# Four-layer graph network: attention tables in elements, one side scatter fewer per group, and scatters and a division moved

**Profiler page.** One profiled execution on the slowest core, in us unless ns is written; L12 is line 12 of the kernel. 1 busy time (PEld: TensorE's weight loads), 2 busy tenths in 40 slices (PEclk: granted clock), 3 DMA queues, 4 the chain that ended last, 5 costly groups with the idle time before them and its releaser, 6 DMA issues. The chain is left out here.

```text
span 9068.7 us, 123548 instructions
## 1 busy us (share of the span) xinstructions
PE 4697.6 (52%) x20876; PEld 3508.6 (39%) x20877; DVE 4011.0 (44%) x13532; ACT 1857.8 (20%) x5323; POOL 6476.7 (71%) x6615
## 2 busy tenths in 40 slices
PE   0000046555555556796666663455555555465556
PEld 0000035444444444443444443344444444354444
DVE  7786045555411112434777774222222222355555
ACT  0000000000100001122666662000000000155555
POOL 2777777777677776676777775777777777477774
PEclk9999986887777777897888886677777777755556
DMA  1001045555333334234444442333343333533334
GB/s 51 2 2 39 2 125 155 154 154 144 116 107 104 104 103 105 75 139 152 115 115 114 116 109 67 96 104 104 104 104 104 104 104 104 138 80 80 78 80 93
DMA packets 446765, 895.37 MB, mean 99 GB/s; under 512 B 148470, under 2 KB 265076, under 8 KB 439540
## 3 DMA queue, kind: packets, MB, share of 16 engines
q0 software_dynamic: 276352, 607.67, 26.1%
q1 hardware_dynamic: 169972, 282.76, 9.4%
HBM read 767.63 MB, written 108.83 MB: 97 GB/s over the span
## 5 line engine op out<-in xcount | busy, mean ns | idle before, releaser
L573 POOL DMA_INDIRECT g_rows<-h,g_idx x1664 | 1613.9, 970 | 539.2 <-issue 505.6
L573 POOL DMA_INDIRECT l2d_rows<-support,l2d_idx x1664 | 1595.8, 959 | 514.8 <-issue 506.2
L647 PE MATMUL l2d_part<-l2d_rows,l2d_hot 128*128 128x256 f32 x3328 | 1213.3, 544 | 908.8 <-DMA l2d_rows<-support,l2d_idx 905.9
L647 PE MATMUL g_part<-g_rows,g_hot 128*128 128x257 f32 (+1 forms) x3328 | 1197.9, 538 | 907.5 <-DMA g_rows<-h,g_idx 901.6
L647 PEld LDWEIGHTS l2d_part<-l2d_rows,l2d_hot 128*128 128x128 f32 x3328 | 928.6, 286 | 1193.9 <-issue 990.9
L647 PEld LDWEIGHTS g_part<-g_rows,g_hot 128*128 128x128 f32 x3328 | 916.0, 282 | 1157.4 <-issue 958.1
L217 POOL DMA_INDIRECT rec_dst<-so_rec_ring,so_addr_ring x781 | 779.4, 998 | 385.7 <-issue 240.2
L1110 POOL DMA_INDIRECT k_x<-l_rows,l1a_idx x832 | 850.7, 1022 | 280.0 <-issue 233.4
L1110 POOL DMA_INDIRECT k_x<-l_rows,l3a_idx x832 | 809.2, 973 | 331.8 <-issue 235.9
L1247 PE MATMUL l1a_part<-k_x,l1a_hot 128*128 128x264 f32 x1664 | 638.2, 507 | 436.4 <-ACTq L1158 326.2
L1247 PE MATMUL l3a_part<-k_x,l3a_hot 128*128 128x130 f32 x1664 | 567.4, 482 | 388.9 <-DVEq L1443 190.9
(11 more groups left out here) (428 smaller groups left out, 8080.9 us busy)
## 6 DMA issues: line engine op xcount, KB each, us to landing
g_keyrow<-edge_keys SPq DMA_DIRECT2D x104, 512.0 KB, 4.1
l_rows<-l1p_out SPq DMA_DIRECT2D x49, 1056.0 KB
g_rows<-h,g_idx POOLq DMA_INDIRECT x1664, 2.8
l1a_local_row<-edge_locals SPq DMA_DIRECT2D x52, 512.0 KB
l2d_rows<-support,l2d_idx POOLq DMA_INDIRECT x1664, 2.7
l3a_local_row<-edge_locals SPq DMA_DIRECT2D x52, 512.0 KB
k_x<-l_rows,l1a_idx POOLq DMA_INDIRECT x832
k_x<-l_rows,l3a_idx POOLq DMA_INDIRECT x832
```

What stands on the lines that cost most here:

```text
L573: pool.indirect_dma_start(out=rows[:, j, u, 0:width], out_offset=None, in_=table, in_offset=bass.IndirectOffsetOnAxis(ap=idx[:, j, u:u + 1 ...
L647: nc.tensor.matmul(flat(part[:, bass.ds((buckets[u] + n * NB) % RUNS, 1), 0:cols]), hot[:, j, u, :], rows[:, j, u, 0:cols], start=False, s ...
```

**Starting point.**

| | us |
|---|---|
| median of 3 runs | 9084.28 |
| lowest to highest | 9073.94 to 9090.14 |
| the profiled execution | 9070.5 |
| its span | 9068.7 |
| GpSimd (POOL) busy | 6476.7 (71%) |
| TensorE (PE) busy | 4697.6 (52%) |
| VectorE (DVE) busy | 4011.0 (44%) |
| ScalarE (ACT) busy | 1857.8 (20%) |

**Task.**

```python
def _L1_gnn_ref(x, W, attn_src, attn_dst, edge_index, edge_type):
    h_all = jnp.einsum('nf,rof->rno', x, W).reshape(r, n, h, d)
    src, dst = (edge_index[0], edge_index[1])
    h_src = h_all[edge_type, src]
    h_dst = h_all[edge_type, dst]
    scores = jnp.einsum('ehd,hd->eh', h_src, attn_src) + jnp.einsum('ehd,hd->eh', h_dst, attn_dst)
    scores = jnp.where(scores > 0, scores, NEG_SLOPE * scores)
    amax = jnp.maximum(jax.ops.segment_max(scores, dst, num_segments=n), 0.0)
    w = jnp.exp(scores - amax[dst])
    denom = jax.ops.segment_sum(w, dst, num_segments=n) + 1e-12
    w = w / denom[dst]
    msg = h_src * w[..., None]
    out = jax.ops.segment_sum(msg, dst, num_segments=n)
    return out.reshape(n, h * d)
...
h = jnp.maximum(_layernorm(x, axis=-1), 0.0)
x = x + _L0_gnn_ref(h, ..., edge_index)
h = jnp.maximum(_layernorm(x, axis=-1), 0.0)
x = x + _L1_gnn_ref(h, ..., edge_index, edge_type_8)
h = jnp.maximum(_layernorm(x, axis=-1), 0.0)
x = x + _L2_gnn_ref(h, edge_index, edge_type_11, ...)
h = jnp.maximum(_layernorm(x, axis=-1), 0.0)
x = x + _L3_gnn_ref(h, src, dst, ...)
```

**Modification.** Four things. (1) The packed table holds PSUM and SBUF places in elements instead of bank and bucket numbers, and is split in two: `walk` for TensorE and VectorE, `leave` for ScalarE, so that unpacking needs no multiplication by a row or bank length. (2) `SHARE` goes from 2 to 1: one scatter per group instead of two in `l1a`. (3) The 52 scatters come elsewhere: 44 behind the last gather of `l1a`, 10 behind that of `g0`, 8 behind that of `g1`, and `l1d` has 28 instead of 38. (4) In `l1d` the division runs before the wait for x. The bucket tables of the two orders also share one buffer, on partitions 0 and 32.

```diff
-SHARE = 2
-ASIDE = {"e0": 26, "s0p": 100, "s1p": 100, "l1x": 8, "l1f": 10, "l1p": 316, "l1d": 38, "l2p": 70, "l3f": 6, "l3w": 4}
+SHARE = 1
+ASIDE = {"e0": 26, "s0p": 100, "s1p": 100, "l1x": 8, "l1f": 10, "l1p": 316, "l1a": 44, "l1d": 28, "l2p": 70, "l3f": 6, "l3w": 4, "g0": 10, "g1": 8}
 BANKS = 2
-EMPTY = 64
-BANK = 256
-NEED = 512
+WORDS = 512
+NEED = 4 * WORDS
+FROM = 1 << 14
...
                         nc.vector.tensor_scalar(order.walk[:, :], of, BANKS - 1, None, ALU.bitwise_and)
+                        nc.vector.tensor_scalar(order.leave[:, :], of, float(ACCW), None, ALU.mult)
                         dve.drain()
-                        nc.vector.scalar_tensor_tensor(out=order.walk[:, :], in0=order.walk[:, :], scalar=float(EMPTY), in1=of,
+                        nc.vector.tensor_scalar(whence[:, :], order.walk[:, :], float(WORDS), None, ALU.mult)
+                        dve.drain()
+                        nc.vector.scalar_tensor_tensor(out=order.leave[:, :], in0=whence[:, :], scalar=float(FROM), in1=order.leave[:, :],
                                                        op0=ALU.mult, op1=ALU.add)
                         dve.drain()
-                        nc.vector.tensor_scalar(rest[:, :], order.walk[:, :], -1.0, float(EMPTY * BANKS + NB), ALU.mult, ALU.add)
+                        nc.vector.tensor_scalar(order.walk[:, :], order.leave[:, :], -1.0, float(BANKS * WORDS * FROM + NB * ACCW),
+                                                ALU.mult, ALU.add)
...
-                        nc.vector.tensor_tensor(rest[:, :], rest[:, :], goes_on[:, :], ALU.mult)
+                        nc.vector.tensor_tensor(order.walk[:, :], order.walk[:, :], goes_on[:, :], ALU.mult)
...
+        bring_records, scatter = scatter_part(c, box, ASIDE.get(tag, 0))
...
+                bring_records(sp)
...
+                scatter(pool)
 
...
+
+
+def within(nc, value, high):
+    return nc.s_assert_within(value, 0, high, skip_runtime_bounds_check_because="made within these bounds by the sort")
+
+
+def leave_of(nc, engine, order, tile, n):
+
+    return table_of(nc, engine, order.leave, tile, n, BANKS * WORDS * FROM + NB * ACCW)
 
...
                 def empty(k, u0, n):
-                    what = walk_of(nc, mybir.EngineType.Activation, order, k * GA + u0, n)
+                    what = leave_of(nc, mybir.EngineType.Activation, order, k * GA + u0, n)
                     for u in range(n):
-                        bank = flat(part[:, bass.ds(within((what[u] // EMPTY) % (BANK // EMPTY), BANKS), 1), 0:cols])
-                        row = flat(sums[:, bass.ds(within(what[u] % EMPTY, NB), 1), 0:cols])
+                        bank = flat(part)[:, bass.ds(within(nc, what[u] // FROM, BANKS * WORDS), cols)]
+                        row = flat(sums)[:, bass.ds(within(nc, what[u] % FROM, NB * ACCW), cols)]
                         act.wait_ge(summed, k * GA + (ring * GA + u0 + u + 1))
                         nc.scalar.copy(row, bank)
                         act.drain()
@@ -1244,7 +1255,7 @@
...
                         pe.wait_ge(emptied, (walk[u - u0] // NEED & 1023) + 1)
-                        nc.tensor.matmul(flat(part[:, bass.ds((walk[u - u0] // BANK) % BANKS, 1), 0:cols]), hot[j % 3][:, u, :],
+                        nc.tensor.matmul(flat(part)[:, bass.ds(within(nc, walk[u - u0] % NEED, (BANKS - 1) * WORDS), cols)], hot[j % 3][:, u, :],
                                          rows[:, slot * GA + u, :], start=False, stop=True,
                                          skip_group_check=True).then_inc(summed, 1)
...
-                    a = flat(part[:, bass.ds((walk // BANK) % BANKS, 1), 0:cols]).rearrange("p (h c) -> p h c", h=H)
+                    a = flat(part)[:, bass.ds(within(nc, walk % NEED, (BANKS - 1) * WORDS), cols)].rearrange("p (h c) -> p h c", h=H)
                     nc.vector.tensor_tensor(a, a, shrink[:, :].rearrange("p (h o) -> p h o", o=1).broadcast_to([P, H, C]), ALU.mult)
...
             def _(dve):
+                if before:
+                    before(dve)
                 if loads:
                     dve.wait_ge(loaded, 16 * len(loads))
                 body(dve)
...
             for hd in range(H1):
                 nc.vector.tensor_tensor(m[:, :, hd, 0:D1], m[:, :, hd, 0:D1], over_columns(rden[:, :, hd], D1), ALU.mult)
             dve.drain()
+
+        def add(dve):
             for hd in range(H1):
                 part = x[:, :, hd * D1:(hd + 1) * D1]
-                nc.vector.tensor_tensor(part, part, m[:, :, hd, 0:D1], ALU.add)
-
-        on_vector(nc, "l1d", c, [(x, c.x_d.rearrange("(b p) d -> p b d", p=P))], divide)
+                nc.vector.tensor_tensor(part, part, acc[:, :, hd * C1:hd * C1 + D1], ALU.add)
+
+        on_vector(nc, "l1d", c, [(x, c.x_d.rearrange("(b p) d -> p b d", p=P))], add, before=divide)
 
```

More of the change, by code:

```diff
@@ L365, in tile_buckets @@
                     nc.vector.memset(order.ends[:, NB - 1:NB], (k + 1) * T + 1)
-                    nc.vector.tensor_scalar(order.tile_bucket[:, 0:T // 2], ps_bk[0:1, :], float(NB - 1), None, ALU.min)
-                    nc.vector.tensor_scalar(order.tile_bucket[:, T // 2:T], ps_bk2[0:1, :], float(NB - 1), None, ALU.min)
+                    nc.vector.tensor_scalar(order.tile_bucket[:, 0:T // 2], ps_bk[order.lane:order.lane + 1, :], float(NB - 1), None, ALU.min)
+                    nc.vector.tensor_scalar(order.tile_bucket[:, T // 2:T], ps_bk2[order.lane:order.lane + 1, :], float(NB - 1), None, ALU.min)
                     if order.follows is not None:
@@ L380, in tile_buckets @@
                         of = order.tile_bucket[:, 0:T]
-                        goes_on, rest = after[0:1, :].bitcast(I32), spread[0:1, :].bitcast(I32)
+                        goes_on, whence = after[0:1, :].bitcast(I32), spread[0:1, :].bitcast(I32)
                         nc.vector.memset(goes_on[:, T - 1:T], 0)
@@ L384, in tile_buckets @@
                         nc.vector.tensor_scalar(order.walk[:, :], of, BANKS - 1, None, ALU.bitwise_and)
+                        nc.vector.tensor_scalar(order.leave[:, :], of, float(ACCW), None, ALU.mult)
                         dve.drain()
-                        nc.vector.scalar_tensor_tensor(out=order.walk[:, :], in0=order.walk[:, :], scalar=float(EMPTY), in1=of,
+                        nc.vector.tensor_scalar(whence[:, :], order.walk[:, :], float(WORDS), None, ALU.mult)
+                        dve.drain()
+                        nc.vector.scalar_tensor_tensor(out=order.leave[:, :], in0=whence[:, :], scalar=float(FROM), in1=order.leave[:, :],
                                                        op0=ALU.mult, op1=ALU.add)
                         dve.drain()
-                        nc.vector.tensor_scalar(rest[:, :], order.walk[:, :], -1.0, float(EMPTY * BANKS + NB), ALU.mult, ALU.add)
+                        nc.vector.tensor_scalar(order.walk[:, :], order.leave[:, :], -1.0, float(BANKS * WORDS * FROM + NB * ACCW),
+                                                ALU.mult, ALU.add)
                         dve.drain()
-                        nc.vector.tensor_tensor(rest[:, :], rest[:, :], goes_on[:, :], ALU.mult)
+                        nc.vector.tensor_tensor(order.walk[:, :], order.walk[:, :], goes_on[:, :], ALU.mult)
                         dve.drain()
[L393 to L398, removed]
+                        nc.vector.tensor_tensor(order.leave[:, :], order.leave[:, :], order.walk[:, :], ALU.add)
                         dve.drain()
@@ L401, in tile_buckets @@
                             nc.vector.scalar_tensor_tensor(out=order.walk[:, at:at + T // 2], in0=need[:, :], scalar=float(NEED),
-                                                           in1=rest[:, at:at + T // 2], op0=ALU.mult, op1=ALU.add)
+                                                           in1=whence[:, at:at + T // 2], op0=ALU.mult, op1=ALU.add)
                 place(0, rec)
@@ L1144, in fade @@
                     nc.scalar.activation(shrink[:, :], fall[:, :], ACT.Exp).then_inc(shrunk, 1)
-                def within(value, high):
-                    return nc.s_assert_within(value, 0, high, skip_runtime_bounds_check_because="made within these bounds by the sort")
                 def empty(k, u0, n):
-                    what = walk_of(nc, mybir.EngineType.Activation, order, k * GA + u0, n)
+                    what = leave_of(nc, mybir.EngineType.Activation, order, k * GA + u0, n)
                     for u in range(n):
-                        bank = flat(part[:, bass.ds(within((what[u] // EMPTY) % (BANK // EMPTY), BANKS), 1), 0:cols])
-                        row = flat(sums[:, bass.ds(within(what[u] % EMPTY, NB), 1), 0:cols])
+                        bank = flat(part)[:, bass.ds(within(nc, what[u] // FROM, BANKS * WORDS), cols)]
+                        row = flat(sums)[:, bass.ds(within(nc, what[u] % FROM, NB * ACCW), cols)]
                         act.wait_ge(summed, k * GA + (ring * GA + u0 + u + 1))
```

(9 more changed lines are left out.)

**After the run.** Change in run time: -0.87%.

| | before | after |
|---|---|---|
| median, us | 9084.6 | 9003.85 |
| lowest to highest | 9073.94 to 9090.14 | 9001.07 to 9008.31 |
| ratio, 95% interval | | 0.9913, 0.9896 to 0.993 |
| span of the profiled execution | 9068.7 | 9006.5 |

The median is 80.8 us shorter. The profiled executions differ by 62.2 us, and it is these that the traces account for: the profiled execution of the kernel before lies 14 us under its median, that of the changed kernel 4.5 us above, so 18.6 us of the difference of the medians are in no trace.

What follows compares the result with a forecast made beforehand. The prediction took GpSimd and the equally full ScalarE to bound layer 1's attention, where the change mostly acts. Its terms, -80 + 8 - 12 + 12 - 20 = -92 us, gave 8992 us, range 8930 to 9050 us.

Steps and rivals of the forecast that it cites:

- the prediction's central step: In layer 1's attention GpSimd (1.36 us a gather) and ScalarE (1.33 us a tile) are about equally full; both must get shorter.
- ScalarE's addresses: Addresses in elements drop multiplications from the 0.50 us gap before each ScalarE copy out: 0.1 us, 1.6 us a group.
- The loop: Layer 1's attention: 52 scatters of 1.3 us leave GpSimd (68 us), some 15 us of its 46.6 us idle freed: -80 us.
- Behind the loop: After layer 1's last gather, 44 scatters need 57 us where GpSimd idles 59.6 us before the next stage's records: +8 us.
- Division: Layer 1's division runs under the reload of x, and 28 scatters replace 38, which took 55 us: -12 us.
- First two gather stages: They get 10 and 8 scatters, 23 us, half hidden in their tails: +12 us.
- Layer 3's attention: GpSimd sets its pace at 1.37 us a gather, 235.9 us of idle its issue; faster addresses give only some 20 us.
- The strongest way to slower: ScalarE keeps layer 1's pace, the removed scatter frees nothing, 62 scatters behind gathers add 8 + 23 us: about 9112 us; slower 0.04.

**Why the prediction came out right, and where it was off.**

The forecast was 8992 us, in 8930 to 9050; measured are 9003.85 us, a gain of 80.8 us where 92 were forecast. The traces account for 62.2 us: for the prediction's own terms they give -69.5 us in all, and +7.3 us lie in stretches for which it had no term. That the medians come so near to the forecast is in part the spread between executions.

**The main cause** is the loop of layer 1's attention, 58.7 of the 62.2 us between the profiled executions. Two engines were full in it at once, GpSimd with gathers and scatters and ScalarE with emptying PSUM banks, and the change shortened both. Each part alone does little: with the tables in elements alone that loop was 5.5 us shorter (the kernel took 0.9967 of the time before), with the scatters moved alone 13.8 us (0.9987), with both and the division left where it was 59.5 us (0.9908). That both had to get shorter was the prediction's central step, and it was right.

**ScalarE's addresses.** The estimate was 0.1 us a tile, and it was right. With the tables in elements the register work ahead of a copy is one group of operations where it was two. The trace of the kernel before, and then of the changed one (ns min/median/max; both attentions):

```profile
L1155 ACTq FUSED_REGOPS  x3328: 46/115/191, 4238.7 to 9011.1; - x196
```

```profile
L1166 ACTq FUSED_REGOPS  x1664: 131/139/177, 4249.2 to 8948.8; - x185
```

Where ScalarE waits for nothing, the gap before a copy out went from 0.45 to 0.34 us:

```profile
5056.17 0.38 ACT L1155 COPY k_acc<-l1a_part  x1 [0.45 <-issue]
```

```profile
4741.97 0.38 ACT L1166 COPY k_acc<-l1a_part  x1 [0.34 <-issue]
```

All gaps together fell only from 414.8 to 351.0 us, 0.077 us a tile, since part of what was saved turned into waiting.

**The loop, -80 forecast, -58.7 measured: this term was mis-sized.** The step that failed is that only GpSimd and ScalarE were counted. The forecast took 68 us of scatters from GpSimd and 15 us more from its waits. But its gathers grew from 1022 to 1053 ns, 25 us in all, and the idle before them fell by 9.4 us. Giving the 25 us back was worth nothing: with the one-hot matrices made by instructions that leave the gathers alone, they took 50 us less and the loop only 3.7 us. With ScalarE relieved of 1.5 us a group as well (2 of 16 one-hot tiles cast, the rest left out) it stayed at 1181.7 us. What held the changed loop is a third limit, the round between VectorE and TensorE: 11.6 us a group from VectorE's subtraction of the maxima to its release of the next group's first matmul, and 11.3 us on TensorE from there to the next maxima. Together they are 22.9 us in the changed kernel and in both kernels with one or the other relief, and 24.2 us before; some 1.2 us less in each of 52 groups is about 64 us, near the 58.7 measured. That neither GpSimd's nor ScalarE's relief moves this round is shown; that a shorter half would shorten the loop was not tried.

**Behind the loop, +8 forecast, +7.6 measured.** The 44 scatters behind the last gather need 57 us, and GpSimd had been idle for 59.6 us there. It now waits 10.9 us for the next stage's records behind them.

**Division, -12 forecast, -13.1 measured.** The prediction gave one sum for two causes, the division under the reload of x and ten scatters fewer in the stage, and named the division first. Put back behind the load, the division costs 1.4 us (51.9 against 50.5 us), which is no more than the spread between executions (49.3 to 51.0 us in kernels that all have it ahead). What brought the time are the ten scatters fewer: with the scatters alone moved the stage fell from 63.6 to 53.6 us. The division did get hidden (VectorE is done 12 us before the scatters), but each scatter beside it takes 1.40 us instead of 0.97, and the scatters, not VectorE, now end the stage.

**First two gather stages, +12 forecast, +4.8 and +5.0 measured.** More than half of the 23 us of scatters lies in the tails. With the scatters alone moved the same stretches grew by 2.7 and 2.9 us; what differs between the two is spread between executions.

**Layer 3's attention, -20 forecast, -15.1 measured.** Its gathers take as long as before from first to last (1061.5 and 1062.0 us), which fits the prediction's reading that GpSimd sets the pace there. The gain lies behind the last gather, 127.7 to 112.6 us: ScalarE's last copy out of a bank starts 70.2 us behind it in the kernel before and 55.1 us in the changed one. The sums lagged behind the gathers, and with cheaper addresses they lag less: the stretch takes 112.1 us with the tables in elements alone and 127.6 us with the scatters moved alone. The prediction did not say where the 20 us would lie.

**The strongest way to slower** (ScalarE's gap is drain and semaphore, not arithmetic) falls: the gap fell with the arithmetic, 0.45 to 0.34 us. Had it been so, the kernel with the scatters alone moved shows what would have come: 0.9987 rather than slower, since even there the loop lost 13.8 us. (Its 8 + 23 us come to 9115 us, not 9112.)

**What to carry to other kernels.**

Where two engines are both full in a loop, shorten both or expect little: a part alone here brought 5.5 or 13.8 us, and the two 59.5 us. The sign is an engine whose idle time is all "issue" and short gaps; register arithmetic ahead of a small instruction belongs to its cost, though the busy time doesn't count it. Before sizing a gain by the two fullest engines, follow one group through the trace and time the round that closes on itself: here VectorE's half and TensorE's half gave 22.9 us a group, under which no relief elsewhere went. The sum of waits by releaser did not show it: the same once-a-group wait was put down to ScalarE in one kernel and to VectorE in another.

**What the runs showed of the hardware.**

- GpSimd's indirect transfers are held up by VectorE instructions with both inputs in SBUF. In the changed kernel's division stage a scatter takes 1.40 us beside them and 0.97 us without, and one is issued per VectorE instruction of 1.71 us. In layer 1's attention the mean gather is 1053 ns with the one-hot matrices made by such instructions and 993 ns with them made from one SBUF tensor and a per-partition scalar. The Trainium skill, SBUF — State Buffer, section "Who interferes with whom", says that a VectorE instruction with two SBUF inputs contends with a GpSimd instruction that reads SBUF; this case's traces agree. It also notes that `tensor_tensor` was not seen to stall such transfers; here, with their indices in SBUF, it does (0.97 to 1.40 us).
- A VectorE cast of 128x2048 from f32 to bf16, with one SBUF input, lengthens gathers as well: with it (1.23 us, once per 16 gathers) the mean gather of layer 3's attention went from 973 to 1024 ns. The same section of the Trainium skill has casts among the instructions that can take the shared ports, when their operands meet conditions; the longer gathers fit that, but no run here shows in which mode the cast ran.
- One group of register operations ahead of a ScalarE copy takes 115 to 139 ns (median), beside a copy of 378 ns. Dropping one of two groups took 0.11 us off the gap where ScalarE waits for nothing (0.45 to 0.34 us), 77 ns on average over all gaps.
